# Query and key norms and turning split by image, and half of the down-projection in another result bank

**Trace summary.** The page is one execution under the profiler, slowest core; times in us unless marked ns, Lnnn a source line. Parts: engine busy times, 40 slices in busy tenths (PEclk is TensorE's granted clock), DMA queues, the critical chain, the costliest instruction groups (busy, mean ns, idle before and its releaser), DMA issues. The chain is left out here.

```text
span 4180.4 us, 83027 instructions
## 1 busy us (share of the span) xinstructions
PE 3624.0 (87%) x28702; PEld 2335.8 (56%) x28702; DVE 2633.1 (63%) x5224; ACT 2085.8 (50%) x3424; POOL 1761.9 (42%) x1395
## 2 busy tenths in 40 slices
PE   2688889889889898888898897269999999999997
PEld 1466666656666665666566565145555555555554
DVE  3566766766767667667667665665555555555554
ACT  1454444454444444444444543245556655565554
POOL 1123333233233233233332321037666666666666
PEclk8799999999999999999999998579999999999999
DMA  7322322322222223223223211613332323323222
GB/s 138 43 38 43 51 37 43 51 39 45 46 45 48 37 47 51 37 43 51 39 41 51 40 22 53 171 44 47 62 66 46 64 45 66 66 44 67 45 45 46
DMA packets 297490, 219.83 MB, mean 53 GB/s; under 512 B 107846, under 2 KB 284680, under 8 KB 297208
## 3 DMA queue, kind: packets, MB, share of 16 engines
q1 hardware_dynamic: 188562, 155.40, 19.3%
q0 software_dynamic: 107264, 62.29, 9.6%
q10 hardware_dynamic: 1496, 0.01, 0.0%
HBM read 115.76 MB, written 62.74 MB: 43 GB/s over the span
## 5 line engine op out<-in xcount | busy, mean ns | idle before, releaser
L1709 DVE SCALAR_TENSOR_TENSOR hTs<-hTe,scales,hTs 128x456 f16<-128x456 f32 x514 | 322.4, 687 | 446.1 <-ACT hTs L1208 446.1
L1514 DVE TENSOR_TENSOR pr<-pr,bias_t 114x684 f32<-114x684 f32 x512 | 476.5, 955 | 178.7 <-ACT pr L1075 178.4
L1884 POOL DMA_INDIRECT out_dram<-contrib,idx_cur x256 | 532.8, 2081 | 101.3 <-issue 76.8
L1075 ACT ACTIVATE pr<-SC 114x684 f32<-114x684 f32 x512 | 377.6, 745 | 319.1 <-PE SC L479 319.1
L949 PE MATMUL SC<-xgT,ws 128*128 128x456 f16 x2316 | 469.0, 357 | 0.0
L1877 POOL DMA_INDIRECT xg<-xn_rows,idx_cur x264 | 394.9, 1496 | 117.2 <-issue 61.2
L398 PE MATMUL G<-img,w1t 128*128 128x392 f32 x768 | 345.2, 541 | 74.3 <-DMA img<-turned 56.7
L949 PEld LDWEIGHTS SC<-xgT,ws 128*128 128x128 f16 x2316 | 227.3, 98 | 220.7 <-issue 2.9
L539 PE MATMUL SC<-yT,w1m 128*128 128x456 f16 x1536 | 323.1, 357 | 18.5 <-ACT yT L1107 11.2
L1208 ACT ACTIVATE hTs<-hTe,scales 128x456 f16<-128x456 f32 x514 | 330.7, 670 | 0.0
L1810 POOL TENSOR_TENSOR rstd<-mv,ln_eps 114x4 f32<-114x4 f32 x32 | 22.9, 716 | 729.5 <-DVE mv L1369 729.5
(11 more groups left out here) (274 smaller groups left out, 7252.5 us busy)
## 6 DMA issues: line engine op xcount, KB each, us to landing
raw<-in_x_dram SPq DMA_DIRECT2D x192, 196.0 KB, 6.3
img<-turned SPq DMA_DIRECT2D x384, 98.0 KB, 2.8
we<-in_L_ffn_W_dram SPq DMA_DIRECT2D x34, 1024.0 KB, 7.5
out_dram<-stage SPq DMA_DIRECT2D x32, 456.0 KB
xn_rows<-stage SPq DMA_DIRECT2D x32, 456.0 KB
xg<-xn_rows,idx_cur POOLq DMA_INDIRECT x264, 3.8
out_dram<-contrib,idx_cur POOLq DMA_INDIRECT x256, 5.5
bias_by_distance<-pr SPq DMA_DIRECT2D x1, 2429.6 KB, 30.1
```

What stands on the lines that cost most here:

```text
L1075: act.activation(pr[g % 4][:, :, :], SC[g % 2][0:T, :, 0:QW], ACT.Exp).then_inc(exp_done, 1)
L1514: dve.tensor_tensor(pr[g % 4][:, :, :], pr[g % 4][:, :, :], bias_t[:, 2 * pair:2 * pair + 2, :], ALU.mult).then_inc(probs_done, 1)
L1709: dve.scalar_tensor_tensor(hTs[:, 1, m, :], hTe[:, m, :], scale_at(scales, 2, e), hTs[:, 0, m, :], ALU.mult, ALU.subtract).then_inc(h_spli ...
L1884: pool.indirect_dma_start(out=out_rows, out_offset=bass.IndirectOffsetOnAxis(ap=idx_cur[k4][:, t:t + 1], axis=0), in_=contrib[k][:, t, :], ...
```

**Starting point.**

| what | us |
|---|---|
| median of three runs | 4191.89 (4186.33 to 4194.12) |
| span of the profiled execution | 4180.4 |
| PE (TensorE matmul) busy | 3624.0 (87%) |
| DVE (VectorE) busy | 2633.1 (63%) |
| ACT (ScalarE) busy | 2085.8 (50%) |
| POOL (GpSimd) busy | 1761.9 (42%) |
| PE L561 down-projection first half, idle before it | 103.3 |
| one pair in the loop, from one first turning block to the next (1524.50 to 1600.54) | 76.04 |

**Computes.**

```python
xn = _rms_norm(_layernorm(h), ln1_w)
q, k, v = xn @ Wq, xn @ Wk, xn @ Wv               # 16 heads of 16
q = q * rsqrt(sum(q*q) + 1e-6)                    # per head, the same for k
attn = (einsum('bqhd,bkhd->bhqk', q, k) + bias) * scale
attn = softmax(where(key before query, attn, -1e6))
y = einsum('bhqk,bkhd->bqhd', attn, v) @ Wo + x
z = relu(_rms_norm(y, ln2_w) @ W1) @ W2           # 256 -> 1024 -> 256
return z + y
```

**Modification.**

- `qkT` is laid out by image; a turning block holds two pairs of heads of one image. Blocks 0 to 3 (first image) go through bank `G[1]`, blocks 4 to 7 (second image) through `G[0]`.
- VectorE does squares, roots, scaling and splitting of the first image's two tiles ahead of the attention. Squares and roots of the second image follow; its scaling stands after the second mask and its splitting after the fourth. ScalarE's high parts and TensorE's turning blocks of the second image stand in the attention too (after exponentials 2 and 3; in steps 4 to 7).
- On TensorE the up-projection's last two blocks stand after two of the four query/key products.
- The down-projection's first half is accumulated in `Y[0]` in place of the second half of `SC[1]`, and starts without waiting for all eight low parts of the hidden layer. Eight of its pieces stand before the first turning block where ten stood, and two between the first and the second.
- Some steps of the next pair's first layer are in earlier slots.

```diff
--- before.py
+++ after.py
-        qkT = s1("qkT", [128, H // 2, 2, W], F16)
+        qkT = s1("qkT", [128, 2, H // 2, 2, S], F16)
...
-            "qkT": [("qkT", c) for c in range(H // 2)],
+            "qkT": ([("qkT", 4 + k) for k in range(4)], [("qkT", k) for k in range(4)]),
...
-        def pe_qkT(part, j, c):
-            if c == 0:
-                pe.wait_ge(qk_normed, j + 1)
-                pe.wait_ge(qk_copied, j + 1)
-            key = ("qkT", c)
+        def pe_qkT(part, j, k):
+
+            b, lo = k // 4, 2 * (k % 4)
+            if k % 4 == 0:
+                pe.wait_ge(qk_normed, 2 * j + (b + 1))
+                pe.wait_ge(qk_copied, 2 * j + (b + 1))
+            key = ("qkT", k)
             part.wait_free(pe, *key)
-            dst = part.g(*key)[:, 0:W].bitcast(F16)
-            for s in range(2):
-                for t in range(NT):
-                    h = s * H + 2 * c
-                    last = pe.transpose(dst[:, s * W + t * T:s * W + (t + 1) * T],
-                                        qkp[:, t, h:h + 2, :].rearrange("p h d -> p (h d)"), ident_h[:, :])
+            dst = part.g(*key)[:, 0:W].bitcast(F16).rearrange("p (c s w) -> p c s w", c=2, s=2)
+            for c in range(2):
+                for s in range(2):
+                    for half in range(2):
+                        h = s * H + 2 * (lo + c)
+                        last = pe.transpose(dst[:, c, 1 - s, half * T:(half + 1) * T],
+                                            qkp[:, 2 * b + half, h:h + 2, :].rearrange("p h d -> p (h d)"), ident_h[:, :])
             pe_block(part, key, last)
 
         def pe_scores(part, j, g, first):
             b, pair = g // (H // 2), g % (H // 2)
-            if b == 0:
-                part.wait_evacuated(pe, "qkT", pair)
+            if pair % 2 == 0:
+                part.wait_evacuated(pe, "qkT", 4 * b + pair // 2)
             if not (first and g < 2):
                 pe.wait_ge(exp_done, NG * j + (g - 1))
-            if g == 1 and not first:
-                pe.wait_ge(first_half_taken, j)
             for hh in range(2):
                 lo = HP * hh
                 rows = slice(lo, lo + HP)
-                o = b * S
                 dst = SC[g % 2]
-                pe.matmul(dst[0:T, hh, 0:S], qkT[rows, pair, 1, o:o + T], qkT[rows, pair, 0, o:o + S],
-                          start=True, stop=True)
-                last = pe.matmul(dst[0:T, hh, S:QW], qkT[rows, pair, 1, o + T:o + S], qkT[rows, pair, 0, o + T:o + S],
-                                 start=True, stop=True)
+                keys, queries = qkT[rows, b, pair, 0, :], qkT[rows, b, pair, 1, :]
+                pe.matmul(dst[0:T, hh, 0:S], keys[:, 0:T], queries, start=True, stop=True)
+                last = pe.matmul(dst[0:T, hh, S:QW], keys[:, T:S], queries[:, T:S], start=True, stop=True)
             last.then_inc(scores_done, 1)
...
+            if u == 0 and not first:
+                pe.wait_ge(first_half_taken, j)
...
         def w2_bank(part, b):
-            return SC[1][:, 1, :] if b == 0 else part.g("w2", 1)
+            return Y[0] if b == 0 else part.g("w2", 1)
 
         W2_PIECES = [(b, 2 * b + t, m) for b in range(2) for t in range(2) for m in range(0, MC, 2)]
 
@@ -551,8 +553,6 @@
                 b, t, lo = W2_PIECES[n]
                 if n < 8:
                     pe.wait_ge(hid_low_done, MC * j + (lo + 2))
-                if n == 0:
-                    pe.wait_ge(hid_low_done, MC * j + MC)
                 if n == 8:
...
-        for m, steps in ((0, {11: 1, 12: 1, 13: 1, 15: 1, 16: 1, 18: 1}), (1, {22: 1, 24: 1, 26: 1, 27: 1, 29: 1, 30: 1})):
+        for m, steps in ((0, {7: 1, 9: 1, 11: 1, 13: 1, 15: 1, 16: 1}), (1, {22: 1, 24: 1, 26: 1, 27: 1, 29: 1, 30: 1})):
...
-            for n in range(0, 10, 2):
+            for n in range(0, 8, 2):
                 w2(n)
             pe_qkT(part, j, 0)
+            w2(8)
             pe_qkT(part, j, 1)
-            w2(10)
             pe_scores(part, j, 0, first)
             pe_scores(part, j, 1, first)
-            pe_qkT(part, j, 2)
+            w2(10)
             for g in range(NG):
                 pe_slot(part, j, 2 * g)
                 if g + 2 < NG:
                     pe_scores(part, j, g + 2, first)
-                if g + 3 < H // 2:
-                    pe_qkT(part, j, g + 3)
+                if g in (0, 2):
+                    pe_qkT(part, j, 2 + g // 2)
                 pe_slot(part, j, 2 * g + 1)
+                if 4 <= g < 8:
+                    pe_qkT(part, j, g)
                 if g % 2 == 1:
                     pe_pv(part, j, g // 2, first)
...
-                pe_qkv(part, i)
+                pe_qkv(part, i, QKV[0:2])
                 for m in range(MC - 2, MC):
                     pe_w1(part, i - 1, m)
+                pe_qkv(part, i, QKV[2:])
                 pe_attention(part, i)
...
-            def queries_keys(part, j):
-                if part.kind != "first":
-                    act.wait_ge(qk_normed, j)
-                for t in range(NT):
+            def queries_keys(part, j, b):
+                if part.kind != "first" and b == 0:
+                    act.wait_ge(qk_normed, 2 * j)
+                for t in range(2 * b, 2 * b + 2):
                     part.wait_filled(act, "qk", t)
                     act.activation(qkraw[:, t, :], part.g("qk", t)[0:T, 0:2 * D], ACT.Identity,
                                    scale=word(w_unscale, QKV_K, T)).then_inc(evacuated[part.bank("qk", t)], 1)
+
+            def values(part):
...
-                qkT_evacuate(act, part, 0)
+                qkT_evacuate(part, 0)
                 for g in range(NG):
                     act.wait_ge(scores_done, NG * j + (g + 1))
                     if not (first and g < 4):
                         act.wait_ge(pv_done, NG // 2 * j + (g // 2 - 1))
                     act.activation(pr[g % 4][:, :, :], SC[g % 2][0:T, :, 0:QW], ACT.Exp).then_inc(exp_done, 1)
-                    if g % 2 == 0 and g + 2 < H // 2:
-                        qkT_evacuate(act, part, g + 2)
+                    if g == 1:
+                        qkT_evacuate(part, 2)
+                    if g in (2, 3):
+                        high_parts(j, (g,))
+                    if g in (5, 6, 7):
+                        qkT_evacuate(part, g - 1)
                     if g % 4 == 1 and g > 1:
                         y_copy(part, j, g // 4 - 1)
...
-                queries_keys(part, i)
+                queries_keys(part, i, 0)
                 relu(i - 1, range(MC - 2, MC))
-                high_parts(i, range(NT))
+                queries_keys(part, i, 1)
+                values(part)
+                high_parts(i, range(2))
                 act.activation(warm[:, 1:2], warm[:, 0:1], ACT.Exp).then_inc(exp_loaded, 1)
                 exps(part, i)
...
-            def qk_norm(part, j):
-                def sums(t):
-                    part.wait_evacuated(dve, "qk", t)
-                    step(dve.tensor_tensor(sqb[:, :], qkraw[:, t, :], qkraw[:, t, :], ALU.mult))
-                    return dve.reduce_sum(ss[:, t, :], sqb[:, :].rearrange("p (h d) -> p h d", d=HD), AX.X)
-
-                for t in range(NT):
-                    step(sums(t))
-
-                x_, r_ = ss[:, :, :].rearrange("p t h -> p (t h)"), rn[:, :, :].rearrange("p t h -> p (t h)")
-                a_ = nwt[:, :]
+            def qk_sums(part, t):
+                part.wait_evacuated(dve, "qk", t)
+                step(dve.tensor_tensor(sqb[:, :], qkraw[:, t, :], qkraw[:, t, :], ALU.mult))
+                step(dve.reduce_sum(ss[:, t, :], sqb[:, :].rearrange("p (h d) -> p h d", d=HD), AX.X))
+
+            def qk_roots(b):
+                ts = slice(2 * b, 2 * b + 2)
+                x_, r_ = ss[:, ts, :].rearrange("p t h -> p (t h)"), rn[:, ts, :].rearrange("p t h -> p (t h)")
+                a_ = nwt[:, b * 4 * H:(b + 1) * 4 * H]
                 step(dve.tensor_scalar(x_, x_, RMS_EPS, None, ALU.add))
                 step(dve.tensor_scalar(a_.bitcast(I32), x_.bitcast(I32), 1, None, ALU.arith_shift_right))
                 step(dve.tensor_scalar(r_.bitcast(I32), a_.bitcast(I32), -1.0, float(0x5f3759df), ALU.mult, ALU.add))
@@ -1438,15 +1452,16 @@
                     step(dve.tensor_tensor(a_, r_, r_, ALU.mult))
                     step(dve.scalar_tensor_tensor(a_, a_, -0.5, x_, ALU.mult, ALU.mult))
                     step(dve.scalar_tensor_tensor(r_, a_, 1.5, r_, ALU.add, ALU.mult))
-                step(dve.tensor_tensor(rn[:, :, 0:H], rn[:, :, 0:H], sc_q[:, :, :], ALU.mult))
-                if part.kind != "first":
-                    hid_low(j - 1, range(MC - 2, MC))
-                for t in range(NT):
+                step(dve.tensor_tensor(rn[:, ts, 0:H], rn[:, ts, 0:H], sc_q[:, ts, :], ALU.mult))
+
+            def qk_scale(b):
+                for t in range(2 * b, 2 * b + 2):
                     q = qkraw[:, t, :].rearrange("p (h d) -> p h d", d=HD)
```

(73 more changed lines are left out.)

**Outcome.** Change in run time: -4.4%.

The changed kernel takes 3995.8 us (median of 4 runs, 3992.67 to 4006.89) against 4190.39 us before (4 runs): ratio 0.9556, 95% interval 0.954 to 0.9572. That is 195 us less; the forecast was 4083 us, 109 less than the 4192 it started from. The profiled span went from 4180.4 to 3990.9 us, 189.5 less.

A forecast was written before the change was run, and what follows sets the result against it. TensorE was taken to pace the kernel. Waits of 4.3 us a pair go and about 1.2 come, leaving 3.1 x 31 = 96 us; with 13 us of clock, 4192 - 109 = 4083 us, range 4040 to 4135.

The forecast's parts named there:

- Two waits, 3.3 us ahead of the down-projection and 1.0 us at the second turning block, go: TensorE's waits for the last two low parts and for a result bank vanish, taking away 4.3 us a pair.
- VectorE reaches its first mask some 2 us sooner: In VectorE's queue, despite the second image's squares and roots ahead of it, the first mask comes some 2 us sooner.
- The estimate of 6.4 us for the second image's squares and roots: VectorE work before its first mask: 6.4 us, of which squares 3.1 and half-wide roots 3.3.
- The second image's turning blocks, copied by ScalarE between exponentials, make TensorE wait 1.2 us before the fourth value product: In the attention, four turning blocks copied by ScalarE between exponentials cost TensorE a new wait of about 1.2 us a pair.
- The clock gives 13 us: First-half down-projection matmuls, 6.3 us a pair against 5.45 at full clock: without the idle, half of 0.85 x 31, 13 us.

**Why the prediction was wrong.**

The prediction said 4083 us (4040 to 4135) and measured was 3995.8. The direction and the place were right; the saving was 195 us in place of 109.

**The main cause of the gain** is that VectorE's norm ahead of the turning was halved, and that the down-projection then had a bank of its own. Before, VectorE did squares, roots, scaling and splitting of all four tiles, 17.7 us (1582.59 to 1600.31), and TensorE turned the first block 0.2 us after its end. Now two tiles go ahead, 11.0 us (1543.24 to 1554.27), and the third score pair starts 21.07 us behind the query/key product in place of 25.73: 4.66 us of the 4.87 by which an undisturbed pair became shorter. Of the 4.66 us, 3.91 are TensorE's idle time that has gone (4.81 to 0.90 us); 0.75 are work that left this stretch, in part the third turning block, which stands behind the third score pair now and found idle time there.

With everything but the new bank, a pair took 73.00 us against 76.00 before, and the kernel 4088.85 against 4181.57 us. That run also had the turning by image and the earlier steps of the next first layer, so the halved norm's share is read from the trace and not from a run that had it alone. The new bank in front of the old norm gave 0.10 us a pair (kernel 4173.35 us), but behind the split norm it gives another 1.87 us, for in the old bank the second score pair has to wait until VectorE has read it (1.81 us).

Point by point:

- *Two waits, 3.3 us ahead of the down-projection and 1.0 us at the second turning block, go, and each is worth its length.* Both went, and the sum of 4.3 is near the measured 4.87; but that is in part luck, for neither length was its price. With the bank part alone, 1.32 us of idle were left at the down-projection and 1.71 us came up at the turning. The 1.0 us wait, put back into the new kernel, cost 0.22 us a pair, since TensorE otherwise waits 0.9 us for VectorE right behind it. And other idle time went that was in no term: 0.5 us at the third score pair and 1.1 us behind it.
- *VectorE reaches its first mask some 2 us sooner.* Mis-sized: from 24.82 to 20.85 us behind the query/key product, 4.0 sooner. The estimate of 6.4 us for the second image's squares and roots was good (1554.18 to 1560.47, 6.3).
- *The second image's turning blocks, copied by ScalarE between exponentials, make TensorE wait 1.2 us before the fourth value product.* **This is the step that failed most.** From the third score pair to the fourth value product it took 14.17 us after and 14.30 before, and the idle time in it fell from 1.44 to 0.32 us, 0.22 of it a wait for VectorE and none listed for ScalarE's copies; the steps of the next pair's first layer stand in earlier slots there. A new wait did come, 0.9 us at the third score pair for VectorE's copy, but inside the 4.66 us. With 31 pairs the term of 1.2 us took 37 us off the forecast gain.
- *The clock gives 13 us.* Mis-sized by half: 26 us. Half of the lost time was taken as recoverable, for which nothing spoke; in the trace 17 of 30 pairs were 1.5 us long or more before and 2 of 30 after. With 3.0 us of idle put back in front of the down-projection, each pair but one of 31 ran its matmuls slower behind it and lost about 1.67 us beside the 2.26 us of the wait itself, and the kernel took 4115.77 us.
- *Not counted:* the very first pair, where TensorE waited 19.7 us for the norm and now 13.7.

In sum, the gain was 87 us larger than forecast. The 1.2 us wait that did not come is 37 of them, the 4.87 in place of 4.3 us a pair another 18, the clock 13, the first pair 6; together 74. The other 13 us I have not taken apart; the 5 us by which the gain in the medians exceeds that in the profiled spans are among them.

On the clock, the Trainium skill's page "TensorE: Matmul & The Clock Gate", section "HAM oscillation — how this bites in real kernels", tells of a kernel that waits for a transfer in each step and starts each step at half rate, for about 1.67 us of throttled time a step, half of which is loss. The trace of the kernel with the idle put back agrees with the pattern, a fall in nearly every pair. The size differs: here 1.67 us is the loss itself, as the first half of the down-projection took 7.12 us in place of 5.45.

**What to carry to other kernels.**

A wait has to be priced by what would hold its engine next if it were gone: here a wait of 1.0 us, put back, cost 0.22 us, and the down-projection's wait of 3.3 us, given a bank of its own, left 3.03 us of idle. Read the last end of the chain behind it (in the kernel before, VectorE's split, which ended 0.2 us ahead of the turning) before its length goes into a sum. A shorter chain on a second engine can open the value of a change that is worth little by itself, as the bank was (0.10 us a pair alone, 1.87 behind the shorter norm): price such parts together. And idle time of the TensorE that sets the pace may cost more than its length, by the clock in the matmuls after it: 2.26 us for the wait and 1.67 us for the clock, where 3.0 us of idle were put back.

**What the runs showed of the hardware.**

The granted clock fell behind rather short waits of TensorE, but not every time. Behind one wait of 1.81 us (down-projection in its old bank, norm split; 0.36 us of work in the 2 us window that holds most of that wait) the next windows ran at 0.77 and 0.50, and the matmuls there were slow in 19 of 31 pairs. Behind 3.02 us, put back into the new kernel, they were slow in 30 of 31 pairs; behind 3.30 us, in the kernel before, in 15 of 31 (7.1 us or more for 48 matmuls in place of 5.45). With two waits of 1.32 and 1.71 us, with 4.8 us of matmuls between them, 13 of 30 pairs were long. So the length of one wait did not decide alone. What else does was not tried. A long pair was in most cases 1.5 to 1.7 us longer than an undisturbed one.
